# A transformer block whose norms take seven small operations each for the inverse root, not eight

## The diff under test

The chain of a norm's inverse root had a seed and three Newton steps of two operations each. Now it has a seed with other constants, one Newton step of two operations and one third-order step of three. The operation numbered 7 is gone from the chains of `xh`, `y`, `x2` and `z`; operations 0 to 6 stand where they stood. Operation 6 was a square times the scaled variance (`a`, with three tensor operands) and is now the last product (`r`, with two). The norms of the first batch row and of the last tiles are as they were.

```diff
-LN_OPS = 2 + 2 * NEWTON
+ROOT_SCALE, ROOT_SEED = -0.5298169851303101, 519898352.0
+ROOT_FIRST, ROOT_MIDDLE, ROOT_LAST = 1.590299129486084, 1.98297119140625, 1.7694787979125977
+LN_OPS = 7
...
-            eng.tensor_scalar(dst, src, mv[:, 0:1], r[:, NEWTON:NEWTON + 1], ALU.subtract,
+            eng.tensor_scalar(dst, src, mv[:, 0:1], r[:, 3:4], ALU.subtract,
...
-                elif step % 2 == 0:
-                    at = step // 2 - 1
-                    dve.tensor_scalar(a[:], r[:, at:at + 1], r[:, at:at + 1], half_var[:], ALU.mult,
-                                      ALU.mult).then_inc(root, 1)
+                elif step == 2:
+                    dve.tensor_scalar(a[:], r[:, 0:1], r[:, 0:1], half_var[:], ALU.mult, ALU.mult).then_inc(root, 1)
+                elif step == 3:
+                    dve.tensor_scalar(r[:, 1:2], a[:], ROOT_FIRST, r[:, 0:1], ALU.add, ALU.mult).then_inc(root, 1)
+                elif step == 4:
+                    dve.tensor_scalar(a[:], r[:, 1:2], r[:, 1:2], half_var[:], ALU.mult, ALU.mult).then_inc(root, 1)
+                elif step == 5:
+                    dve.tensor_scalar(r[:, 2:3], a[:], ROOT_MIDDLE, a[:], ALU.add, ALU.mult).then_inc(root, 1)
                 else:
-                    at = step // 2
-                    dve.tensor_scalar(r[:, at:at + 1], a[:], 1.5, r[:, at - 1:at], ALU.add, ALU.mult).then_inc(root, 1)
+                    dve.tensor_scalar(r[:, 3:4], r[:, 2:3], ROOT_LAST, r[:, 1:2], ALU.add, ALU.mult).then_inc(root, 1)
...
-                if has["mix"]:
-                    root_step("x2", n - MIX_LAG, 7)
...
-                if has["xt"]:
-                    root_step("xh", n + LEAD, 7)
...
-                if has["ffn"]:
-                    root_step("z", n - FFN_LAG, 7)
...
                     root_step("y", n - PROJ_LAG, 6)
-                    root_step("y", n - PROJ_LAG, 7)
```

More of the change, by code:

```diff
@@ L348, in build @@
                              sb(f"{name}_half_var", [P, 1], F32), sb(f"{name}_a", [P, 1], F32),
-                             sb(f"{name}_r", [P, NEWTON + 1], F32))
+                             sb(f"{name}_r", [P, 4], F32))
             ln_sems[name] = (sem(f"{name}_stats"), sem(f"{name}_aggr"), sem(f"{name}_root"),
@@ L1577, in root_step @@
                 if step == 0:
-                    dve.tensor_scalar(half_var[:], mv[:, 1:2], eps, -0.5, ALU.add, ALU.mult).then_inc(root, 1)
+                    dve.tensor_scalar(half_var[:], mv[:, 1:2], eps, ROOT_SCALE, ALU.add, ALU.mult).then_inc(root, 1)
                 elif step == 1:
-                    dve.tensor_scalar(r[:, 0:1].bitcast(I32), half_var[:].bitcast(I32), -0.5, RSQRT_SEED, ALU.mult,
+                    dve.tensor_scalar(r[:, 0:1].bitcast(I32), half_var[:].bitcast(I32), -0.5, ROOT_SEED, ALU.mult,
                                       ALU.add).then_inc(root, 1)
-                elif step % 2 == 0:
-                    at = step // 2 - 1
-                    dve.tensor_scalar(a[:], r[:, at:at + 1], r[:, at:at + 1], half_var[:], ALU.mult,
-                                      ALU.mult).then_inc(root, 1)
-                else:
-                    at = step // 2
-                    dve.tensor_scalar(r[:, at:at + 1], a[:], 1.5, r[:, at - 1:at], ALU.add, ALU.mult).then_inc(root, 1)
+                elif step == 2:
[6 more added lines that the diff above has]
+                    dve.tensor_scalar(r[:, 2:3], a[:], ROOT_MIDDLE, a[:], ALU.add, ALU.mult).then_inc(root, 1)
+                else:
+                    dve.tensor_scalar(r[:, 3:4], r[:, 2:3], ROOT_LAST, r[:, 1:2], ALU.add, ALU.mult).then_inc(root, 1)
             def roots(name, k):
@@ L1970, in _ @@
             root_step("xh", 0, 6)
-            root_step("xh", 0, 7)
             values_low("v1", -1, 1)
@@ L2003, in early @@
                     root_step("xh", 1, 6)
-                    root_step("xh", 1, 7)
                 if has["prev"]:
```

## The computation

```python
def _layernorm(x, axis=-1, eps=1e-05):
    m = jnp.mean(x, axis=axis, keepdims=True)
    v = jnp.var(x, axis=axis, keepdims=True)
    return (x - m) / jnp.sqrt(v + eps)
...
    x = x + _layernorm(_L0_attn_ref(_layernorm(x, axis=-1), ...), axis=-1)
    x = x + _layernorm(_L0_ffn_ref(_layernorm(x, axis=-1), ...), axis=-1)
```

## The kernel as it stood

| what | before |
|---|---|
| median of three runs | 2159.37 us (2158.67 to 2161.04) |
| the profiled execution: time, span | 2158.2 us, 2156.4 us |
| TensorE (PE) busy | 2060.5 us, 96% |
| VectorE (DVE) busy | 1923.5 us, 89% |
| GpSimd (POOL) busy | 1797.3 us, 83% |
| ScalarE (ACT) busy | 1766.0 us, 82% |
| granted TensorE clock, mean | 0.989 of full speed |

### One profiled run, no edit

The page is one execution under the profiler, slowest core; times in us unless marked ns, Lnnn a source line. Parts: engine busy times, 40 slices in busy tenths (PEclk is TensorE's granted clock), DMA queues, the critical chain, the costliest instruction groups (busy, mean ns, idle before and its releaser), DMA issues. The chain is left out here.

```text
span 2156.4 us, 76507 instructions
## 1 busy us (share of the span) xinstructions
PE 2060.5 (96%) x29913; PEld 1385.0 (64%) x29913; DVE 1923.5 (89%) x5232; ACT 1766.0 (82%) x2663; POOL 1797.3 (83%) x1491
## 2 busy tenths in 40 slices
PE   5899999999999999999999999999999999999976
PEld 2456666666666666676676666666666667667655
DVE  7888889999999999999999999999999999888857
ACT  4799888888888888888888888888888888888744
POOL 3678778988898898888898898888889898888862
PEclk9999999999999999999999999999999999999988
DMA  7111223323223322222332322332322332222251
GB/s 182 41 51 51 51 58 76 73 54 72 67 64 75 80 57 65 63 70 69 81 66 59 68 73 64 75 80 50 73 64 66 73 78 49 58 54 68 59 130 39
DMA packets 337656, 148.01 MB, mean 69 GB/s; under 512 B 173072, under 2 KB 336528, under 8 KB 337296
## 3 DMA queue, kind: packets, MB, share of 16 engines
q1 hardware_dynamic: 337296, 143.11, 27.6%
HBM read 25.04 MB, written 43.06 MB: 32 GB/s over the span
## 5 line engine op out<-in xcount | busy, mean ns | idle before, releaser
L2330 POOL TENSOR_TENSOR probs<-probs_f,probs 128x1024 f16<-128x1024 f32 (+3 forms) x704 | 1115.8, 1600 | 162.3 <-ACT probs L1207 160.7
L1187 ACT ACTIVATE probs_f<-score_ps,score_unit 128x1024 f32<-128x1024 f32 (+3 forms) x704 | 620.2, 881 | 252.4 <-DVE score_ps L1661 121.0
L1643 DVE TENSOR_REDUCE row_max<-max_ps 128x2 f32<-128x1024 f32 (+1 forms) x634 | 623.8, 1001 | 2.1 <-PE max_ps L777 1.3
L1207 ACT CAST probs<-probs_f 128x1024 f16<-128x1024 f32 (+3 forms) x704 | 572.2, 814 | 17.6
L811 PE MATMUL misc<-v_pair,probs 128*128 128x65 f16 x4608 | 439.1, 194 | 0.3 <-DVE y L1827 0.3
L812 PE MATMUL misc<-v_pair,probs 128*128 128x64 f16 x4608 | 437.9, 193 | 0.0
L813 PE MATMUL misc<-v_pair,probs 128*128 128x65 f16 x4608 | 437.0, 193 | 0.0
L811 PEld LDWEIGHTS misc<-v_pair,probs 128*128 128x128 f16 x4608 | 415.9, 97 | 32.7 <-issue 26.9
L812 PEld LDWEIGHTS misc<-v_pair,probs 128*128 128x128 f16 x4608 | 417.8, 97 | 0.6
L813 PEld LDWEIGHTS misc<-v_pair,probs 128*128 128x128 f16 x4608 | 417.9, 97 | 0.0
L675 PE MATMUL misc<-xT,w_split 128*128 128x512 f16 x1512 | 361.7, 381 | 0.5 <-DVE v_calc L1616 0.4
(11 more groups left out here) (240 smaller groups left out, 3787.6 us busy)
## 6 DMA issues: line engine op xcount, KB each, us to landing
v_pair<-v_calc SPq DMA_DIRECT2D x64, 516.0 KB, 3.9
o_scratch<-o_stage SPq DMA_DIRECT2D x128, 256.0 KB, 3.5
xh<-x SPq DMA_DIRECT2D x56, 128.0 KB, 3.0
x_res<-x SPq DMA_DIRECT2D x56, 128.0 KB, 3.0
out<-tail SPq DMA_DIRECT2D x56, 128.0 KB, 1.7
shift_all<-shift_row SPq DMA_DIRECT2D x256, 1.0 KB
probs<-wqkv SPq DMA_DIRECT2D x3, 1024.0 KB, 7.5
probs<-band_scratch SPq DMA_DIRECT2D x8, 144.0 KB, 4.3
```

Of the source, the lines that this page charges most:

```text
L1187: nc.scalar.activation(dst, score_ps[t % 2][:, :, 0:width], ACT.Exp, scale=score_unit[:]).then_inc(exp_done, 1)
L1207: nc.scalar.copy(dst, src).then_inc(hi_done, 1)
L1643: last = dve.tensor_reduce(dst[:, :, i % 4:i % 4 + 1], tile[:, :, col:col + width], AX.X, ALU.max)
L2330: pool.tensor_tensor(low, copy_of(par + ahead, t)[:, 0:2 * width], high, ALU.subtract).then_inc(lo_done_pool, 1)
```

## Timing with the edit

Change in run time: -0.33%.

| | before | after |
|---|---|---|
| median | 2159.13 us (8 runs, 2157.97 to 2161.04) | 2151.97 us (8 runs, 2148.24 to 2154.50) |
| the profiled execution: time, span | 2158.2, 2156.4 us | 2148.24, 2146.4 us |
| PE busy | 2060.5 us | 2055.5 us |
| DVE busy | 1923.5 us | 1893.0 us |

The ratio is 0.9967, 95% interval 0.9956 to 0.9978: the change wins 7.2 us. The profiled executions differ by 10.0 us, as that of after was the fastest of its eight.

The account below looks back on a forecast made before the run. TensorE and VectorE were taken to bind the steady part together; VectorE would shed some 50 us, but TensorE then limits, so some 20 us of its 54 us of waits were counted: 2140 us, range 2124 to 2157 us.

Parts of the forecast that it names:

- TensorE and VectorE bind the steady part together: Steady part, 1000 to 1600 us: TensorE busy 594.84 us of 600, VectorE 558.20 us with its apparent slack not real.
- VectorE is slightly the later of the two: Steady part: VectorE waits only 6.6 us for TensorE, whose weight loads wait 10.7 and 7.6 us for VectorE's maxima.
- VectorE's relief: Four removed 128x1 operations a step and a cheaper operation 6 free 0.9 us a step, some 50 us over 56 steps.
- a bit over a third as real: some 20 us: TensorE's weight loads wait some 54 us for maxima over 56 steps; much is hidden under matmuls, some 20 us is gained.
- GpSimd's earlier start on `x2`: x2's root reaches GpSimd, which waits for it, earlier; no size given.
- The way to the other side: Lost filler between y's operations 3 and 4, and norms taken ahead of softmax tiles, make bubbles; kernel ends at 2166 us.

## Afterwards

### Why the prediction was right in direction and wrong in size

The main cause of the measured outcome: a step of this kernel has a shortest length of 31.71 us, set by TensorE's list together with waits that hold none of the removed operations, and the kernel before was already at 31.97 us on average. In it eight late steps, which carry three norms and not four, stood at 31.73 us already. Less work on VectorE's chains could win at most the difference, 0.26 us a step or 11 us. It won half of that, 0.13 us a step and 5.8 us over the 44 steps with all four norms, and the kernel went from 2159.13 to 2151.97 us, 7.2 us; the forecast was 19 us, to 2140. When the chains were cut to four operations, which takes another 1.7 us a step off VectorE, the steps stood at 31.80 us against 31.83, and the kernel at 2146.54 us.

- "TensorE and VectorE bind the steady part together" held, as a knee: a point from which less of VectorE's work gives little and more of it costs much. One operation less in each chain gave 7.2 us; one more in each of the kernel before, 1.2 us a step, cost 50.0 us, and a step grew by 1.00 us. The Trainium skill, "Perfetto Trace Analysis", section "Identifying the Most-Contended Engine", names the engine of the highest occupancy as the one to optimise first, and has TensorE's own headroom judged by its FLOPs or by the busy share of its weight loads instead. By occupancy that was TensorE at 96% and not VectorE at 89%; by the weight loads' 64% it would have been VectorE. The runs agree with the occupancy for time taken away and not for time added.

- "VectorE is slightly the later of the two" was wrong for what matters. It was read from VectorE's small waits (6.6 us in 600). But VectorE came to its waits for TensorE and ScalarE with almost nothing in hand, so that the first tenths freed were spent there. By the medians over the steps it waited 0.24 us longer ahead of the product on the softmax tile that ScalarE delivers, 0.24 and 0.09 us longer ahead of two bias additions on TensorE's scores, and 0.06 us longer ahead of ScalarE's values. With four operations it waited 21.2 us in 600 for TensorE's value products and 21.0 us for its scores, against 6.0 and 4.4 us with seven.

- VectorE's relief, forecast as 0.9 us a step, came out at about 0.68 us. By the distances between starts, medians over the steps: 0.38 us in the tail of `y` together with `z`'s operation 7, 0.18 us in the chain of `x2` (1.12 to 0.94 us), and 0.06 us each for operation 6 of `xh` and `z`. `z`'s operation 7 gave nothing, as `y`'s operation 4 comes 0.31 us behind operation 3 with it and without it. `xh`'s operation 7 gave nothing either. It stood between the last maxima and their join, which are 1.25 us apart with it and without it.

- The step that failed: "a bit over a third as real: some 20 us". It took the 54 us that weight loads wait for maxima, scaled to the whole kernel, for a wait that VectorE's load makes. Time taken off the chains did not shrink them: the two waits were 10.7 and 7.6 us in 600 before, 11.0 and 7.6 us after, and 10.8 and 8.1 us with four operations (a ninth operation in each chain raised the first to 16.2 us). TensorE's one clear stop among them, 0.38 us a step, ends when VectorE has reduced a fill of maxima. VectorE's stretch up to there begins when ScalarE delivers the values' high part, and holds two bias additions and the token mix, but no operation of the four chains up to the end of that reduction. Shortening one of those additions by 0.27 us won 8.1 us, the stop went from 0.38 to 0.11 us and the first wait from 11.0 to 4.7 us; shortening an equal one ahead of that delivery won 0.4 us. Both stand against the changed kernel's median, which is uncertain by 1.4 us here. Sized by the steps' excess over the shortest, 44 x 0.26 = 11 us, the term would have had its upper bound; the steps gave 5.8 us of it.

- GpSimd's earlier start on `x2` came, and paid nothing. Its wait for that root fell from 49.9 to 2.1 us between 60 and 2060 us, and its wait for ScalarE's softmax tiles rose from 160.1 to 202.2 us.

- The way to the other side, lost fillers and an earlier norm on GpSimd, did not come about as a loss. One filler was lost, `z`'s operation 7 ahead of `y`'s operation 4, and the join of the maxima stands bare; neither made a step longer than before.

- Left open: what makes single steps long. Of the 44 steps 20 took over 31.8 us after, and 27 before. By the mean distances between TensorE's starts, the 0.13 us won lie spread: some 0.03 us each at the stop of 0.38 us, in one group of value products and ahead of one score tile, and the rest in smaller pieces. Which engine began the loss in each step is not shown, nor why half of the 0.26 us stayed.

### What to carry to other kernels

Before pricing time off an engine that is almost the limit, lay the kernel's steps side by side: if many already have the same shortest length, what can be won is at most their mean excess over it, here 0.26 us of 32, and not the sum of the waits. A wait of the limiting engine is worth only what lies between its release and the other engine's last wait ahead of it; work taken away outside that stretch ends as idle time at that wait. And measure both directions: near such a knee the last operation gives back 7 us, and the next one costs 50.

### What was not expected of the hardware

- A 128x1 product of a chain costs VectorE 0.12 to 0.13 us from start to start when the next operation doesn't wait for it, and the form with three tensor operands 0.18 to 0.19 us. When the next one waits for it, the distance is 0.31 to 0.33 us and 0.37 to 0.39 us, with recorded durations of 0.20 to 0.27 us in both cases. A repeat of the last product started 0.31 to 0.32 us behind it although its operands were ready, as it waited for the semaphore of the operation ahead.
- A reduction over 128x1024 is followed by an independent operation after 1.13 us, but by one that waits for its semaphore after 1.25 us. A 128x1 operation laid between the two is free.
- The first half-speed spell behind the steady part lasted about 7 us and began at 2032 us in the profiled execution before and at 2053 us in that after. Runs of the changed kernel spread over 6.3 us while the effect is 7.2 us; the fastest, 2148.24 us, had a mean granted clock of 0.991, and the two slowest, 2154.39 and 2154.50 us, 0.988 and 0.989. That the spell's place makes this spread is likely but not shown.
